# Routing groups of 2, 2, 2, 1 and 1 tiles in a fused attention and mixture-of-experts kernel

## What was changed

The tiles are routed in groups (0, 1), (2, 3), (4, 5), (6) and (7). A group of one tile has 16 blocks of choices and 16 for rounding up, so 16 units; there are 3 x 24 + 2 x 16 = 104 routed units. Units are given out in the same slots as before, the oldest group first, with one step more at the end. Tile 6 is placed and scattered in step 8 and tile 7 in step 9, into a third DRAM region of 4096 rows, which is filled with zeros in eight pieces in the fifth step. The list of experts per unit is a ring of three. The gathers of tile 6 stand in step 11, and only those of tile 7 come after all steps; both tiles stay in x until their sums are stored.

```diff
-GROUPS = STEPS // 2
+TILES = [(0, 1), (2, 3), (4, 5), (6,), (7,)]
+GROUPS = len(TILES)
+PLACED = {ts[-1] + 2: g for g, ts in enumerate(TILES)}
 CHUNKS = 2 * NT
-BLOCKS = 48
-NPAIR = BLOCKS // 2
-ROWS_G = BLOCKS * P
-WORDS = NPAIR
+BLOCKS_OF = [len(ts) * TOK * TOPK // P + E for ts in TILES]
+PAIRS_OF = [n // 2 for n in BLOCKS_OF]
+FIRST_R = [sum(PAIRS_OF[:g]) for g in range(GROUPS)]
+REGION = [0, 1, 0, 1, 2]
+BLOCKS = max(BLOCKS_OF)
+REGION_ROWS = [P * max(n for n, at in zip(BLOCKS_OF, REGION) if at == r) for r in range(max(REGION) + 1)]
+PIECE = 512
+FILL_AT = (1, 2, 4)
+WORDS = BLOCKS // 2
+IN_XSCAN = len(TILES[0]) * NT
+KEPT = STEPS - 2
...
-LAST = STEPS + 2
+LAST = STEPS + 3
...
-PIECES = 12
-COMB_AT = [(6 * SLOTS, 5), (8 * SLOTS, 5), (10 * SLOTS, 5)]
+COMB_AT = [(6 * SLOTS, 5), (8 * SLOTS, 5), (10 * SLOTS, 5), (11 * SLOTS, 3)]
+
+
+def chunks(g):
+
+    return [t * NT + j for t in TILES[g] for j in range(NT)]
+
+
+def columns(g):
+
+    return (0, CHUNKS) if len(TILES[g]) == 2 else (TILES[g][0] % 2 * NT, (TILES[g][0] % 2 + 1) * NT)
+
+
+def last_unit(g):
+
+    return OF_R[FIRST_R[g] + PAIRS_OF[g] - 1]
...
         for u in range(18 if s > STEPS else 16):
-            if 6 <= u < 10 and s < LAST:
+            if 6 <= u < 10 and s - 2 < STEPS:
                 continue
-            behind, now = (s - 5) // 2, (s - 3) // 2
-            g = now if s % 2 == 0 or u >= 12 else behind
-            if 0 <= g < GROUPS and nxt[g] < NPAIR and s >= 2 * g + 3:
-                routed(s, u, g)
+            left = [g for g in range(GROUPS) if nxt[g] < PAIRS_OF[g] and (s, u) >= (TILES[g][-1] + 2, 12)]
+            if left:
+                routed(s, u, left[0])
...
-        xs_dram = [nc.dram_tensor(f"xs_rows{n}", [ROWS_G, 2 * D], F16, kind="Internal").ap() for n in range(2)]
-        y_dram = [nc.dram_tensor(f"y_rows{n}", [ROWS_G, D], F32, kind="Internal").ap() for n in range(GROUPS)]
+        xs_dram = [nc.dram_tensor(f"xs_rows{n}", [rows, 2 * D], F16, kind="Internal").ap() for n, rows in enumerate(REGION_ROWS)]
+        y_dram = [nc.dram_tensor(f"y_rows{n}", [BLOCKS_OF[n] * P, D], F32, kind="Internal").ap() for n in range(GROUPS)]
...
-        ids = sb("ids", [1, 2, WORDS], I32)
+        ids = sb("ids", [1, 3, WORDS], I32)
...
-            g = (s - 3) // 2
-            return g if i == PLACE and s % 2 and 0 <= g < GROUPS else None
+            return PLACED.get(s) if i == PLACE else None
...
-                if s in (1, 2) and i % 4 == 0 and i // 4 < PIECES:
-                    zero_piece(s - 1, i // 4)
+                if s in FILL_AT and i % 4 == 0 and i // 4 * PIECE < REGION_ROWS[FILL_AT.index(s)]:
+                    zero_piece(FILL_AT.index(s), i // 4)
...
                     if v.pair == 0:
-                        sp.wait_ge(scattered, 16 * CHUNKS * TOPK * (v.g + 1))
+                        sp.wait_ge(scattered, 16 * NT * TOPK * (TILES[v.g][-1] + 1))
...
+            def store_chunk(n):
+
+                sp.wait_ge(added, n + 1)
+                t, j = n // NT, n % NT
+                if t < KEPT:
+                    sp.dma_start(ov[t][:, j], xc[:, n % 2]).then_inc(xc_stored[n % 2], 16)
+                else:
+                    sp.dma_start(ov[t][:, j], x[:, t % 2, j]).then_inc(final_stored, 16)
...
                     pool.tensor_tensor(mine[:, :, D:2 * D], xn[:, :, :], mine[:, :, 0:D], ALU.subtract).then_inc(xs_done, 1)
-                g = (s - 3) // 2
-                if s % 2 and 0 <= g < GROUPS and i >= SCATTER:
+                g = PLACED.get(s)
+                if g is not None and i >= SCATTER:
+                    lo, hi = columns(g)
                     if i == SCATTER:
-                        pool.wait_ge(xs_done, 2 * g + 2)
+                        pool.wait_ge(xs_done, TILES[g][-1] + 1)
                         pool.wait_ge(slots_ready, g + 1)
-                        if g < 2:
-                            pool.wait_ge(zero_filled, 16 * PIECES * (g + 1))
+                        held = [h for h in range(g) if REGION[h] == REGION[g]]
+                        if not held:
+                            pool.wait_ge(zero_filled[REGION[g]], 16 * REGION_ROWS[REGION[g]] // PIECE)
                         else:
-                            for v in [OF_R[(g - 1) * NPAIR - 1 - m] for m in range(XGRING)]:
+                            for v in [OF_R[last_unit(held[-1]).r - m] for m in range(XGRING)]:
                                 pool.wait_ge(xg_loaded[v.r % XGRING], 16 * (v.r // XGRING + 1))
-                    mine = [n for n in range(CHUNKS * TOPK) if scatter_slot(n, s) == i]
+                    mine = [n for n in range((hi - lo) * TOPK) if scatter_slot(n, s) == i]
                     if mine:
                         keep_pace(i, s)
                     for n in mine:
-                        c, k = n // TOPK, n % TOPK
-                        pool.indirect_dma_start(xs_dram[g % 2], bass.IndirectOffsetOnAxis(ap=slot_i[:, g % 3, c, k:k + 1], axis=0),
+                        c, k = lo + n // TOPK, n % TOPK
+                        pool.indirect_dma_start(xs_dram[REGION[g]], bass.IndirectOffsetOnAxis(ap=slot_i[:, g % 3, c, k:k + 1], axis=0),
                                                 xs[:, c // NT, c % NT], None).then_inc(scattered, 16)
...
             for m, count in enumerate(group_stored(GROUPS - 1)):
                 pool.wait_ge(y_stored[m], count)
-            for c in range(CHUNKS):
-                gather((GROUPS - 1) * CHUNKS + c)
+            for n in chunks(GROUPS - 1):
+                gather(n, GROUPS - 1)
 
...
 
-            def positions():
-
-                chosen = sel[:, :, :].rearrange("p c e -> p (c e)")
-                width = CHUNKS * E
+            def positions(g):
+
+                lo, hi = columns(g)
+                chosen = sel[:, lo:hi, :].rearrange("p c e -> p (c e)")
+                width = (hi - lo) * E
                 pe.matmul(psF[:, 1, 0:width], before[:, :], chosen, start=True, stop=False)
-                for c in range(1, CHUNKS):
-                    pe.matmul(psF[:, 1, c * E:width], ones[:, :], chosen[:, 0:width - c * E], start=False, stop=c == CHUNKS - 1)
-                for c in range(CHUNKS):
-                    last = pe.matmul(psF[:, 1, width:width + E], ones[:, :], sel[:, c], start=c == 0, stop=c == CHUNKS - 1)
+                for c in range(1, hi - lo):
+                    pe.matmul(psF[:, 1, c * E:width], ones[:, :], chosen[:, 0:width - c * E], start=False, stop=c == hi - lo - 1)
+                for c in range(lo, hi):
+                    last = pe.matmul(psF[:, 1, width:width + E], ones[:, :], sel[:, c], start=c == lo, stop=c == hi - 1)
...
 
             def place(g):
 
-                n = g % 2
-                cols = CHUNKS * E
+                lo, hi = columns(g)
+                cols, blocks = (hi - lo) * E, BLOCKS_OF[g]
+                mine, wide = slice(lo, hi), hi - lo
                 dve.wait_ge(pos_ps, g + 1)
-                dve.wait_ge(xs_done, 2 * g + 2)
+                dve.wait_ge(xs_done, TILES[g][-1] + 1)
...
-                if g >= 2:
-                    dve.wait_ge(up_ps, OF_R[(g - 1) * NPAIR - 1].n + 1)
-                    for v in [OF_R[(g - 1) * NPAIR - 1]]:
-                        for m in v.entries:
-                            dve.wait_ge(down_loaded[m % 4], 16 * (m // 4 + 1))
+                pl.link(dve.tensor_tensor(fill[:, 0:blocks], iota[0:1, 0:blocks].unsqueeze(2).to_broadcast([1, blocks, E]),
+                                          past[0:1].unsqueeze(1).to_broadcast([1, blocks, E]), ALU.is_ge))
+                pl.link(dve.tensor_reduce(owner[:, 0:blocks], fill[:, 0:blocks], AX, ALU.add))
+                pl.link(dve.tensor_scalar(owner[:, 0:blocks], owner[:, 0:blocks], float(E - 1), None, ALU.min))
                 if g >= 3:
-                    dve.wait_ge(added, CHUNKS * (g - 2))
-                two = owner.rearrange("p (w b) -> p w b", b=2)
-                dve.scalar_tensor_tensor(out=ids[0:1, n], in0=two[:, :, 1], scalar=float(E), in1=two[:, :, 0],
+                    gone = last_unit(g - 3)
+                    dve.wait_ge(up_ps, gone.n + 1)
+                    for m in gone.entries:
+                        dve.wait_ge(down_loaded[m % 4], 16 * (m // 4 + 1))
+                    dve.wait_ge(added, chunks(g - 3)[-1] + 1)
...
-                n = (GROUPS - 1) * CHUNKS + c
-                dve.wait_ge(rows_got[buffer(n)], 16 * (gathers_before(n) + TOPK))
-                add_rows(x[:, c // NT, c % NT], rows_ring[buffer(n)], GROUPS - 1, c).then_inc(added, 1)
+            for n in chunks(GROUPS - 1):
+                add_chunk(GROUPS - 1, n)
```

More of the change, by code:

```diff
@@ L135, in routed @@
         nxt[g] += 1
-        units.append(Unit(len(units), s * SLOTS + 3 * u, True, g=g, pair=p, r=g * NPAIR + p))
+        units.append(Unit(len(units), s * SLOTS + 3 * u, True, g=g, pair=p, r=FIRST_R[g] + p))
     for s in range(2, LAST + 1):
@@ L180, in plan @@
             v.stored = stored[4 * v.late + n % 4]
```

(95 more changed lines are left out.)

17 lines of the change are left out of this document (6 added, 11 removed).

## What the kernel has to compute

```python
def _L1_ffn_ref(hidden_states, router_w, bias, gate_w, up_w, down_w, sh_gate_w, sh_up_w, sh_down_w):
    B, S, D = (1, 512, 256)
    E, F = (16, 256)
    ...
    x = hidden_states.reshape(-1, D)
    topk_idx, tw = _route(x, router_w, bias)          # 4 experts per token
    combine = (jax.nn.one_hot(topk_idx, E, dtype=tw.dtype) * tw[..., None]).sum(1)
    h = jnp.einsum('td,edf->etf', x, gate_w)
    u = jnp.einsum('td,edf->etf', x, up_w)
    y = jnp.einsum('etf,efd->etd', jax.nn.silu(h) * u, down_w)
    routed = jnp.einsum('etd,te->td', y, combine)
    sh = jax.nn.silu(x @ sh_gate_w) * (x @ sh_up_w) @ sh_down_w
    return (routed + sh).reshape(hidden_states.shape)
...
x = x + jnp.tanh(g_ffn[1]) * _L1_ffn_ref(_layernorm(x, axis=-1), ...)
```

## Where the time went without the edit

| what | before |
|---|---|
| median of 3 runs | 1580.37 us (1579.68 to 1587.66) |
| profiled execution, its own time | 1587.59 us |
| its span | 1585.9 us |
| mean granted TensorE clock | 0.929 |
| busy TensorE / ScalarE / VectorE / GpSimd | 82% / 68% / 60% / 33% |
| routed units | 96 |

### One profiled run, no edit

One profiled execution on the slowest core, in us unless ns is written; L12 is line 12 of the kernel. 1 busy time (PEld: TensorE's weight loads), 2 busy tenths in 40 slices (PEclk: granted clock), 3 DMA queues, 4 the chain that ended last, 5 costly groups with the idle time before them and its releaser, 6 DMA issues.

```text
span 1585.9 us, 34591 instructions
## 1 busy us (share of the span) xinstructions
PE 1294.5 (82%) x11876; PEld 760.2 (48%) x11876; DVE 950.8 (60%) x2301; ACT 1081.2 (68%) x1781; POOL 527.5 (33%) x505
## 2 busy tenths in 40 slices
PE   5777676887588999988999899889997886788860
PEld 2212242343225554655475546554666575577650
DVE  7997658535743765387538854885467765223323
ACT  4998886767887899878987897768872341222220
POOL 1101121121453221425543445256434334403316
PEclk8868998898799999999999999999998998999995
DMA  8654502503222343464444554434456554679954
GB/s 209 222 193 120 125 1 67 138 1 86 67 83 75 96 122 87 103 167 132 141 114 128 157 135 118 134 101 148 98 137 184 143 136 129 173 182 231 260 174 119
DMA packets 234433, 207.59 MB, mean 131 GB/s; under 512 B 121945, under 2 KB 191137, under 8 KB 234273
## 3 DMA queue, kind: packets, MB, share of 16 engines
q1 hardware_dynamic: 210017, 160.29, 38.2%
q0 software_dynamic: 12288, 33.57, 6.7%
q10 hardware_dynamic: 11968, 11.54, 2.3%
HBM read 110.01 MB, written 70.16 MB: 114 GB/s over the span
## 4 chain that ended last, share of the span: by engine, by line
PE 49%; ACT 22%; DVE 15%; issue 7%; POOL 4%; DMA 2%; another core or an unknown queue 2%; SPq 0%; POOLq 0%; ACTq 0%; DVEq 0%
ACT tanh_tiles L1251 18%; PE psF L1020 8%; PE psE L866 6%; PE psE L868 5%; PE psE L867 5%; PE psY L866 3%; PE psY L868 3%; PE psY L867 3%; PE psF L866 2%; PE psF L867 2%; PE psF L868 2%; POOL work L852 2%; PE psF L872 2%; PE psF L1190 1%
## 5 line engine op out<-in xcount | busy, mean ns | idle before, releaser
L1251 ACT ACTIVATE tanh_tiles<-feat,text_bias 128x512 f32<-128x512 f32 x1232 | 774.4, 713 | 76.6 <-DVE feat L1627 57.7
L1020 PE MATMUL psF<-tanh_tiles,wslide 128*32 128x512 f32 x2464 | 367.8, 654 | 62.4 <-ACT tanh_tiles L1251 59.9
L1656 DVE TENSOR_TENSOR tile<-tile,psE 128x512 f32<-128x512 f32 x128 | 87.5, 684 | 164.0 <-ACT tile L1278 85.2
L799 POOL TENSOR_TENSOR hid<-tile,hid 128x512 f16<-128x512 f32 x76 | 88.3, 1163 | 233.2 <-ACT hid L1270 231.8
L823 POOL DMA_INDIRECT xs_rows<-xs,slot_i x128 | 126.7, 990 | 116.3 <-PE psF L1020 44.4
L1270 ACT CAST hid<-tile 128x512 f16<-128x512 f32 x128 | 78.5, 613 | 120.5 <-DVE tile L1656 96.0
L867 PE MATMUL psE<-xg,up_hi 128*128 128x128 f16 x768 | 147.4, 220 | 10.9 <-issue 10.8
L866 PE MATMUL psY<-down,hid 128*128 128x256 f16 x512 | 142.4, 278 | 16.6 <-issue 11.2
L1278 ACT ACTIVATE tile<-psE 128x512 f32<-128x512 f32 x128 | 75.5, 590 | 117.0 <-PE psE L868 61.7
L868 PE MATMUL psE<-xg,up_lo 128*128 128x128 f16 x768 | 147.0, 220 | 7.2 <-issue 7.1
L866 PE MATMUL psE<-xg,up_hi 128*128 128x128 f16 x768 | 147.5, 220 | 5.8 <-issue 4.7
(11 more groups left out here) (311 smaller groups left out, 2844.8 us busy)
## 6 DMA issues: line engine op xcount, KB each, us to landing
down<-down_split SPq DMA_DIRECT2D x208, 256.0 KB
y_rows<-hid SPq DMA_DIRECT2D x52, 256.0 KB
xs_rows<-peakT SPq DMA_DIRECT2D x24, 512.0 KB, 6.2
y_rows<-tanh_tiles ACTq DMA_DIRECT2D x44, 256.0 KB
down_split<-hid SPq DMA_DIRECT2D x18, 256.0 KB, 3.2
xscan<-in_x SPq DMA_DIRECT2D x8, 512.0 KB, 5.1
x<-in_x SPq DMA_DIRECT2D x8, 512.0 KB, 5.3
w_lin<-w_split SPq DMA_DIRECT2D x15, 256.0 KB
```

Of the source, the lines that this page charges most:

```text
L799: pool.tensor_tensor(hid_lo[:, n], tile[:, v.n % 2], hid_hi[:, n], ALU.subtract).then_inc(glo_done, 1)
L1020: last = pe.matmul(psF[32 * j:32 * j + 32, RHO, :], wslide[:, c, 31 - g:63 - g], tanh_tiles[:, st.at(SETS, 2 * g + c) % HRING, j], start=g ...
L1251: act.activation(tanh_tiles[:, n % HRING, j], feat[:, c], ACT.Tanh, bias=text_bias[:, c, col:col + 1]).then_inc(h_ready, 1)
L1656: dve.tensor_tensor(tile[:, n], tile[:, n], psE[:, (2 * v.n + 1) % 3], ALU.mult).then_inc(g_done, 1)
```

## On the chip

The edit cost 2.7% of the run time.

| what | before | after |
|---|---|---|
| median | 1581.55 us (10 runs) | 1625.91 us (9 runs, 1619.51 to 1630.2) |
| ratio to the kernel before | 1 | 1.0271, 95% interval 1.0244 to 1.0298 |
| profiled execution, its own time | 1587.59 us | 1628.52 us |
| its span | 1585.9 us | 1626.7 us |
| mean granted TensorE clock | 0.929 | 0.927 |

The account below looks back on a forecast made before the run. Bound behind step 9 by TensorE working through routed units, then by GpSimd issuing gathers. 1580 + 46 - 20 - 6 + 6 = 1606 us, taken as 1604; 8 times in 10 between 1588 and 1619.

Parts of the forecast that it names:

- The eight units stand at the end of TensorE's queue: Behind the present end: eight units of rounding up fall into no gap, as steps 3 to 10 stay full; +46 us.
- The last burst of gathers is halved: Behind the last store: tile 6's gathers are issued beside step 11's units, saving 16 x 1.25 = 20 us.
- Step 9 gets shorter: Step 9: the last group's first unit no longer waits for scatters, and placing half the columns is shorter; -6 us.
- 41 matmul records in the 10 us from 1370 us: Step 9: sign that the last group's first unit waits for the 32 scatters, from 1331.0 to 1377.8 us.
- Step 8 gets longer: Step 8: added placement and 16 scatters, VectorE already busy 37 of 50 us, no scan work hiding it; +6 us.
- The rival: Step 9: scatters hold TensorE far beyond one wait; some 30 us back, ending about 1577 us; no chance of its own.
- The last units run faster: End of the kernel: last units may speed up once the third group's gathers are through; 1606 us taken as 1604.

## Review

### Why the prediction was right in its direction and too low in its size

The forecast was 1604 us, between 1588 and 1619; measured were 1625.91, beyond the upper end. It said that the change adds 46 us of units and takes away 20 us of gathers. Both are true, and the first is the main cause of the slower kernel. With the last four units of each single-tile group left out and nothing else changed, the kernel took 0.9994 times the kernel before, where the whole change takes 1.0271 times: the eight units are 44 us. What the forecast had wrong is the price of step 8, in which tile 6 is now placed and scattered: +6 us in the sum, +19.3 us in the trace.

- **The eight units stand at the end of TensorE's queue (forecast +46 us).** Right. Each single-tile group pays for 16 blocks of rounding up, which a pair of tiles had shared, and no slot before the old end was free. Leaving the eight out gave 44 us back; the stretch from the placement of tile 7 to the last matmul lost 46.9 us, and the end grew by 5.9 us, as four gathers of tile 6 slipped behind the last store.
- **The last burst of gathers is halved (-20 us).** Right. GpSimd issues 16 gathers behind the last store and not 32, at the same pitch of 1.25 us. From the last store to the end the profiled span is 28.9 us and not 48.8. With tile 6's gathers put back behind all steps it was 49.0 us again, and by the ratios (1.037 against 1.0271) the kernel was some 16 us slower for it.
- **Step 9 gets shorter (-6 us).** Right in sign: with the number of units made equal, the stretch from the placement of tile 7 to the last matmul is 206 us against 214.9, 9 us less. The forecast saw the gain in a wait for the scatters, and read 41 matmul records in the 10 us from 1370 us as its sign. TensorE was busy for 7.7 of these 10 us, so they are no proof of it, and no run separates the wait from the shorter placement.
- **Step 8 gets longer (+6 us by estimate).** This is the term that failed; it measured +19.3 us, from the last tanh of the scan to the placement of tile 7 164.5 us against 145.2. The forecast saw VectorE 37 of 50 us busy, in a row that begins 26 us ahead of step 8 (over the step itself it was 110 of 145 us), and gave 6 us to the placement and the 16 scatters together; it took the scatters for work that GpSimd does on the side. They aren't. Spreading the scatters of step 8 over every second slot shortened the stretch by 7.9 us, to 156.6. In the burst TensorE has 28 matmuls in 20 us, and VectorE waits 13.2 us for one psE, though the last matmul into it stands at the start of that wait. That the burst costs this time is shown by the run; by which path it holds TensorE and its signals back is open. Of the 11.4 us that stay, the placement's arithmetic is about 6: it takes 6.0 us on VectorE, and two extra passes of it lengthened the stretch by 12.9 us in the profiled execution, and the median time by 8 us, so it has little or no slack there. For the other 5 us no run was made; the 16 scatters are still there when spread, and short thin stretches with them.
- **The rival.** The forecast named, as its strongest way to the other side, that the scatters of step 9 hold TensorE back far more than by the one wait, and expected some 30 us back from halving them. The cost is there and the conclusion was wrong: with two bursts of 16 TensorE's rows are thin twice (some 20 us and 14 us), where with one burst of 32 they were from 1338 to 1352 us and again, more briefly, later. The change moved half of the scatters and spared none. The burst of 16 that stayed in step 9 still costs 12 us: with the scatters of both steps spread, the units behind the placement of tile 7 took 242.5 us, and with those of step 8 alone 254.5.
- **The last units run faster (-2 us).** Not seen: from 1550 to 1590 us a unit takes 5.7 us, and 6.2 us if the waits of the very last one are taken in, against the 5.8 us that the sum counts for every unit. GpSimd still issues the gathers of tile 6 beside them.

With the profiled spans the sum is 3.4 + 19.3 + 38.0 - 19.9 = 40.8 us, the third being the eight units less what step 9 gives back. Against the forecast's 26, 13 of the 15 us that are missing are step 8.

### What to carry to other kernels

Splitting a group costs a share of rounding up for every expert of the new group, and where the engine behind it has no gaps, each unit of it is paid in full; count the units against the free slots before the shorter tail. An operation of an engine that "has time" is priced by what its neighbours do in that time. The busy share of the whole span (82% before and after) doesn't show it. The row of the single stretch does, by TensorE's busy time (7 of 20 us) and by its matmul count, if the matmuls compared are of one size. Where such a burst has no deadline, spread it; here the two together were worth 21 us. The kernel that also left out the eight units ran 1.4% below the one before, but it has no room for a routing that fills more than 24 blocks of a group, so what it gains is no offer.

### What the runs showed of the hardware

While GpSimd issues indirect DMAs one behind the other (14 in 20 us, scatters and gathers mixed), there is a time in which TensorE starts one or two matmuls every 1.4 us without waiting for a semaphore. It sets in 5 to 6 us behind the first of a burst (first scatters at 1204.4, 1352.3 and 1331.0 us, in the changed kernel and the one before; thin rows from 1209, 1358 and 1337). It lasts 21, 14 and 14 us and can be over before the burst is: in the kernel before it ended at 1351 us, and the scatters went on to 1377.8. At 8 indirect DMAs in 20 us it is nearly gone. In the same time those who wait for TensorE start late: ScalarE at 1221.70 us, 13.6 us behind the end of the last matmul that it needs, and VectorE at 1230.44 us, 12.8 us behind. Outside the burst, at 1379 us, it was 0.03 us.

The clock is not the cause. TensorE's granted clock is 0.55 in the mean of the 20 us from 1210 us, near the lower of its levels, 1.2 GHz, but the thin rows come first: in the kernel before, 5 matmuls start from 1338 to 1340 us and 6 from 1358 to 1360 at a granted clock of 1.00.

By which path the indirect DMAs and TensorE meet is open: no run here separates the candidates. A late fetch of instructions is not what the DMA view shows. Between 1208.0 and 1233.5 us it has no packet of either instruction queue under way, and TensorE's rows are dense again from 1230.2 us, before the next packet. The Trainium skill, "Runtime: NRT & Kernel Launch", section "Instruction fetch mechanics", says that a sequencer streams its instructions by a DMA queue of its own in blocks of 16 KiB; the page of the changed kernel agrees on the block size, with 113 packets for 1.85 MB on an instruction queue, 16.4 KB each, but no trace here shows such a fetch being late.

The gather's own row ends long before its data are there: 0.95 us on GpSimd, and 2.75 us for the landing of the twelfth of the last 16, or 2.48 us for the very last one in the kernel before. The Trainium skill, "Perfetto Trace Analysis", section "DMA Instruction — SWDGE (GPSIMD)", says that such a row ends when the descriptors are written and not when the data have moved; the trace agrees.
